# Expert down products turned round, expert sums kept transposed, norms in two groups

**Trace summary.** The page is one execution under the profiler, slowest core; times in us unless marked ns, Lnnn a source line. Parts: engine busy times, 40 slices in busy tenths (PEclk is TensorE's granted clock), DMA queues, the critical chain, the costliest instruction groups (busy, mean ns, idle before and its releaser), DMA issues.

```text
span 958.6 us, 15487 instructions
## 1 busy us (share of the span) xinstructions
PE 792.6 (83%) x6276; PEld 694.5 (72%) x6276; DVE 480.1 (50%) x954; ACT 370.2 (39%) x718; POOL 333.3 (35%) x290
## 2 busy tenths in 40 slices
PE   5775577987699999999947788857999999997646
PEld 3543255655499999999945477647999999996434
DVE  0254459976453222322356455437565555634774
ACT  0121229732144555555420465423444444431220
POOL 0510010994323443343105454335333333301440
PEclk9775788998879999999979999968999999997757
DMA  9400040000002152221040000010123112100000
GB/s 374 145 0 1 1 175 1 1 0 1 0 1 69 64 210 88 89 89 44 2 197 1 1 1 1 2 49 1 67 75 124 67 67 76 58 1 1 3 3 24
DMA packets 9950, 52.10 MB, mean 54 GB/s; under 512 B 2246, under 2 KB 3224, under 8 KB 5784
## 3 DMA queue, kind: packets, MB, share of 16 engines
q1 hardware_dynamic: 9880, 51.12, 14.5%
HBM read 50.56 MB, written 0.56 MB: 53 GB/s over the span
## 4 chain that ended last, share of the span: by engine, by line
PE 68%; DVE 14%; POOL 9%; issue 4%; ACT 4%; DMA 1%; POOLq 0%; SPq 0%; ACTq 0%; DVEq 0%
PE PS L417 45%; PE PS L664 12%; PE PS L825 8%; POOL bc L1000 3%; POOL bc L999 2%; DVE bc L1719 2%; DVE xn L1401 1%; PE PS L427 1%; DMA bc<-w_tok_dram 1%; POOL rstd L955 1%; POOL bc L1030 1%; PE PS L602 1%; DVE st L1387 1%; DVE bc L1735 1%; DVE misc L1738 1%
## 5 line engine op out<-in xcount | busy, mean ns | idle before, releaser
L417 PE MATMUL PS<-bc 32*32 32x68 f32 (+11 forms) x1686 | 138.4, 322 | 49.6 <-DVE bc L1909 14.6
L417 PEld LDWEIGHTS PS<-bc 17*32 17x32 f32 (+8 forms) x1686 | 95.6, 148 | 83.9 <-DVE bc L1909 16.3
L417 PE MATMUL PS<-bc_r 128*128 128x272 f32 x704 | 138.1, 294 | 5.9 <-DVE w_in L1804 5.4
L1010 POOL TENSOR_TENSOR ring_r<-ring,bc_r 128x512 fp32r<-128x512 f32 x64 | 84.0, 1315 | 150.5 <-ACT bc_r L1225 150.5
L1047 POOL TENSOR_TENSOR ring_r<-ring,bc_r 128x768 fp32r<-128x768 f32 x44 | 81.1, 1845 | 137.3 <-ACT bc_r L1314 137.3
L664 PE MATMUL PS<-bc_r 128*119 128x256 f32 (+1 forms) x640 | 123.3, 281 | 0.0
L417 PEld LDWEIGHTS PS<-bc_r 128*128 128x128 f32 x704 | 113.3, 193 | 6.2 <-POOL ring_r L1047 5.6
L1651 DVE TENSOR_TENSOR bc_r<-w_in,bc_r 128x544 fp32r<-128x544 f32 x64 | 46.5, 726 | 139.9 <-ACT bc_r L1241 139.9
L417 PE MATMUL PS<-bc_r,ring_r 128*128 128x272 f32 x352 | 103.5, 294 | 0.0
L417 PE MATMUL PS<-ring_r,bc_r 128*128 128x272 f32 x512 | 101.7, 294 | 0.6 <-issue 0.6
L664 PEld LDWEIGHTS PS<-bc_r 128*119 128x119 f32 (+1 forms) x640 | 94.4, 173 | 0.0
(11 more groups left out here) (260 smaller groups left out, 1456.5 us busy)
## 6 DMA issues: line engine op xcount, KB each, us to landing
ring<-ws_dram SPq DMA_DIRECT2D x11, 1536.0 KB, 6.7
ring<-ws_dram SPq DMA_DIRECT2D x16, 1024.0 KB, 4.9
bc<-w_cat_dram SPq DMA_DIRECT2D x1, 3080.0 KB, 16.7
bc<-w_o_dram SPq DMA_DIRECT2D x2, 1024.0 KB, 14.5
ring<-w_all_dram SPq DMA_DIRECT2D x8, 256.0 KB, 5.3
bc<-patches_dram SPq DMA_DIRECT2D x1, 1632.0 KB
w_in<-w_in_dram SPq DMA_DIRECT2D x1, 1024.0 KB, 5.0
cst<-consts_dram SPq DMA_DIRECT2D x1, 843.5 KB, 4.3
```

The source lines that it names most:

```text
L417: return nc.tensor.matmul(dst, lhsT, rhs, start=start, stop=stop)
L1010: nc.gpsimd.tensor_tensor(lo1[:, q % RING1, :], raw1[:, q % RING1, :], as_f32(hi1[:, q % RING1, :]), ALU.subtract).then_inc(sem("w_lo"), 1)
```

**Starting point.**

| | before |
|---|---|
| median of 3 runs | 960.75 us (958.24 to 961.14) |
| the profiled execution's own time | 960.45 us |
| its span in the trace | 958.6 us |
| PE busy | 792.6 us (83%) |
| DVE busy | 480.1 us (50%) |
| ACT busy | 370.2 us (39%) |
| POOL busy | 333.3 us (35%) |
| chain that ended last: PE, DVE, POOL | 68%, 14%, 9% of the span |
| down products of layer 1 (L664), chain share | 12% |
| down products of layer 2 (L825), chain share | 8% |
| idle time of PE just before L664, before L825 | 0.0 us, 0.0 us |
| HBM traffic over the span | 53 GB/s |

**Task.**

```python
# layer 1: 8 experts, hidden size 1024, two chosen per token, bias b2
scores = relu(x @ Wr + br)
router_weight = softmax(top-2 of scores)          # zero for the rest
h1 = relu(einsum('bsd,edh->ebsh', x, W1) + b1)
y  = einsum('ebsh,ehd->ebsd', h1, W2) + b2
out = einsum('bse,ebsd->bsd', router_weight, y)

# layer 2: 4 reachable experts, hidden size 1408, two chosen per token
h2 = silu(x @ w1[e]) * (x @ w3[e])
y  = h2 @ w2[e]
out = einsum('te,ted->td', cw, y)

# norm ahead of every part
(x - mean) / sqrt(var + 1e-5)
```

**Modification.** The down product now holds a 128 x 128 block of weights and streams 272 tokens of hidden values (two halves, two blocks of output features, three products), so an expert's sums have features on the partitions. DVE (`collect`) multiplies them with a row of token weights that is the same on all partitions, and adds them up in `xT`. The rows are made by TensorE transposes of `rw`, copied by ACT, stored to memory and loaded back on all partitions. When the last expert has ended, TensorE turns the sum back (`back`) and `add_out` adds it to `h`. The bias product of layer 1 moves into `back`. Every norm does tiles 0 to 2 and tiles 3 to 4 as two groups, with two POOL powers, and POOL does the power of `n1f` and `n2f` before any low part of their experts' weights and waits for the last `xn`.

```diff
+EARLY = 3
...
+            def spread_weights(E, stage, rows):
+                row = nc.dram_tensor(f"weight_row_{stage}", (E, TOK), F32).ap()
+                sp.wait_ge(sem("moe_rwT"), 3 * stage)
+                sp.dma_start(row, rwT[0:E, :]).then_inc(sem("st_row"), 16)
+                sp.wait_ge(sem("st_row"), 16 * stage)
+                for e in range(E):
+                    load(rows[e], None, "ld_rw" if e else "ld_rw0", bc(row[e:e + 1, :], [128, TOK]))
...
+                    if g == RING1 // LOADED - 1:
+                        spread_weights(E1, 1, [rwb1[:, e, :] for e in range(E1)])
...
+            def back(stage):
+                for i in range(TILES):
+                    if i == 4:
+                        pe.wait_ge(sem("moe_ev"), 2 * stage - 1)
+                    if stage == 1:
+                        mm(PS[:N[i], i, 0:D], rwT[0:E1, T0[i]:T0[i] + N[i]], w_b2[0:E1, :])
+                for i in range(TILES):
+                    pe.wait_ge(sem("moe_ev"), 2 * stage - (1 if T0[i] + N[i] <= HALF else 0))
+                    for dd in range(KD):
+                        last = nc.tensor.matmul(PS[:N[i], i, 128 * dd:128 * dd + 128], xT[:, dd, T0[i]:T0[i] + N[i]], ident,
+                                                start=stage == 2 and dd == 0, stop=True, skip_group_check=True)
+                    last.then_inc(sem("sum_ps"), 1)
+            def down(C, chunks, offset, w, hidden):
+                for s in range(2):
+                    if C % chunks == 0 and offset + C // chunks >= 1:
+                        pe.wait_ge(sem("moe_acc"), 2 * (offset + C // chunks - 1) + s + 1)
+                    for dd in range(KD):
+                        for a, b in PARTS:
+                            last = mm(sums(dd, s), w[b][:, 128 * dd:128 * dd + 128], half(hidden[a], s),
+                                      C % chunks == 0 and a == b, C % chunks == chunks - 1 and a == LO)
...
-                    for i in range(TILES):
-                        if c == 0 and e >= 1 and i % 2 == 0:
-                            pe.wait_ge(sem("f1_acc"), TILES * (e - 1) + min(i + 2, TILES))
-                        for a, b in PARTS:
-                            last = nc.tensor.matmul(acc(i), h1[:, 2 * (C % SLOTS1) + a, T0[i]:T0[i] + N[i]], w[b],
-                                                    start=c == 0 and i % 2 == 0 and a == b == HI,
-                                                    stop=c == F1C - 1 and a == LO, skip_group_check=True)
...
-                nc.gpsimd.tensor_tensor(rstd[:ROWS, :], var[:ROWS, :], bc(const("mhalf")[:ROWS, :], [ROWS, TILES]),
-                                        ALU.pow).then_inc(sem("norm_rstd"), 1)
+                for z, (a, b) in enumerate(((0, EARLY), (EARLY, TILES))):
+                    pool.wait_ge(sem("norm_var"), 2 * NORMS.index(L) + z + 1)
+                    nc.gpsimd.tensor_tensor(rstd[:ROWS, a:b], var[:ROWS, a:b], bc(const("mhalf")[:ROWS, :], [ROWS, b - a]),
+                                            ALU.pow).then_inc(sem("norm_rstd"), 1)
...
+                rstd_of("n1f")
+                pool.wait_ge(sem("norm_xn"), nth("n1f", TILES - 1))
                 for q in range(C1):
-                    if q == 3:
-                        rstd_of("n1f")
...
+                rstd_of("n2f")
+                pool.wait_ge(sem("norm_xn"), nth("n2f", TILES - 1))
                 for q in range(C2):
-                    if q == 2:
-                        rstd_of("n2f")
...
+            def collect(e, stage, row, last):
+                first = E1 if stage == 2 else 0
+                for s in range(2):
+                    k = 2 * (first + e) + s + 1
+                    dve.wait_ge(sem("moe_y"), k)
...
+                    y = xT[:, :, HALF * s:HALF * (s + 1)]
+                    dst = scaled if e else y
+                    V.tensor_tensor(dst, both(ACC + 2 * s), bc(half(row, s).unsqueeze(1), [128, KD, HALF]), ALU.mult)\
+                        .then_inc(sem("moe_acc"), 1)
+                    if e:
+                        dve.wait_ge(sem("moe_acc"), k)
+                        ins = V.tensor_tensor(y, y, scaled, ALU.add)
...
-                            V.scalar_tensor_tensor(h[:N[i], i, :], PS[:N[i], ACC + i // 2, D * (i % 2):D * (i % 2) + D],
-                                               rw[:N[i], i, e:e + 1], h[:N[i], i, :], ALU.mult, ALU.add)\
-                            .then_inc(sem("f1_acc"), 1)
...
-                norm("n2", h, xn, ("f1_acc", E1 * TILES))
+                add_out("f1", list(range(TILES)), "n2")
...
-                norm("n3", h, xn)
+                add_out("f2", list(range(TILES)), "n3")
```

More of the change, by code:

```diff
@@ L232, in build @@
         assert end <= HEAD
+        (rwb1,), end = carve(BC, end, [(E1, TOK)])
+        assert end <= HEAD
         (lo1, xs1), end = carve(RINGR, 0, [(RING1, W1C), (2 * KD, TOK)])
@@ L240, in build @@
         rwT = w_out[:, :, :].rearrange("p a b -> p (a b)")[:, 0:TOK]
+        xn_flat = xn[:, :, :].rearrange("p a b -> p (a b)")
+        scaled = xn_flat[:, 0:TOK].rearrange("p (d t) -> p d t", d=KD)
+        (rwb2,), end = carve(RING, RING2 * W2C, [(E2 - 1, TOK)])
+        assert end <= 4 * PIECE
+        rwb2 = [rwb2[:, e, :] for e in range(E2 - 1)]
+        rwb2.append(xn_flat[:, TOK:2 * TOK])
         (w_dq, w_dkv, w_uq, w_uk, w_uv, w_o2), end = carve(
@@ L307, in nth_T @@
             return TILES * FED.index(L) + i + 1
-        SUMS = ["f0", "m", "a3"]
+        SUMS = ["f0", "m", "f1", "f2", "a3"]
         def nth_sum(L, i=0):
@@ L317, in down1_over, with sums, row_at @@
             if q % F1C == F1C - 1:
-                engine.wait_ge(sem("f1_y"), TILES * (q // F1C + 1))
+                engine.wait_ge(sem("moe_y"), 2 * (q // F1C + 1))
             else:
-                engine.wait_ge(sem("f1_dn"), q + 1 - (q + 1) // F1C)
+                engine.wait_ge(sem("moe_dn"), q + 1 - (q + 1) // F1C)
         def down2_over(engine, q):
             if q % F2C == F2C - 1:
-                engine.wait_ge(sem("f2_y"), TILES * (q // F2C + 1))
+                engine.wait_ge(sem("moe_y"), 2 * (E1 + q // F2C + 1))
             else:
-                engine.wait_ge(sem("f2_dn"), q + 1 - (q + 1) // F2C)
+                engine.wait_ge(sem("moe_dn"), C1 - E1 + q + 1 - (q + 1) // F2C)
+        def sums(dd, s):
+            return PS[:, ACC + 2 * s + dd, 0:HALF]
+        def row_at(bank, i):
+            return PS[0:E1, bank, HALF + ROWS * (i % 2):HALF + ROWS * (i % 2) + N[i]]
         block = ctx.enter_context(nc.Block())
@@ L388, in _ @@
                     if g == 0:
-                        sp.wait_ge(sem("f1_y"), TILES * E1)
+                        sp.wait_ge(sem("moe_y"), 2 * E1)
                     if g == RING2 // LOADED and stop >= 7:
@@ L400, in _ @@
                          f"ld_g{g % 3}", dram["ws_2"][g])
+                    if g == RING2 // LOADED - 1:
+                        spread_weights(E2, 2, rwb2)
             if stop < 8:
@@ L626, in _, with weight_row @@
                 project_out(3, range(TILES))
-            def acc(i):
-                return PS[:N[i], ACC + i // 2, D * (i % 2):D * (i % 2) + D]
+            def weight_row(E, tiles, banks):
+                for i, b in zip(tiles, banks):
+                    last = nc.tensor.transpose(row_at(b, i)[0:E], rw[:N[i], i, 0:E], ident[:N[i], :N[i]])
+                return last
+            def back(stage):
[18 more added lines that the diff above has]
+                                      C % chunks == 0 and a == b, C % chunks == chunks - 1 and a == LO)
+                    if C % chunks == chunks - 1:
+                        last.then_inc(sem("moe_y"), 1)
+                if C % chunks < chunks - 1:
+                    last.then_inc(sem("moe_dn"), 1)
             if stop >= 4:
@@ L652, in up1 @@
                                           k == 0 and a == b, k == KD - 1 and a == LO)
+                    if C == 4:
+                        pe.wait_ge(sem("moe_rw"), 1)
+                        last = weight_row(E1, range(4), (0, 0, 1, 1))
+                    if C == 5:
+                        last = weight_row(E1, [4], [2])
                     last.then_inc(sem("f1_z"), 1)
                 def down1(C):
-                    e, c = C // F1C, C % F1C
                     pe.wait_ge(sem("f1_h"), C + 1)
-                    w = [v[:, C % RING1, KD * 128:W1C] for v in (hi1, lo1)]
@@ L660, in down1 @@
-                    for i in range(TILES):
-                        if c == 0 and e >= 1 and i % 2 == 0:
-                            pe.wait_ge(sem("f1_acc"), TILES * (e - 1) + min(i + 2, TILES))
-                        for a, b in PARTS:
-                            last = nc.tensor.matmul(acc(i), h1[:, 2 * (C % SLOTS1) + a, T0[i]:T0[i] + N[i]], w[b],
-                                                    start=c == 0 and i % 2 == 0 and a == b == HI,
-                                                    stop=c == F1C - 1 and a == LO, skip_group_check=True)
```

(94 more changed lines are left out.)

**Estimate beforehand.** TensorE was taken to set the time in both expert stages, so matmul time removed comes off the end. Terms 27 + 1 + 10 + 5 - 10 were summed to 33 to 36 us less: 926 us, between 915 and 941.

**Effect.** Run time went down by 2.8%.

| | before | changed |
|---|---|---|
| median | 960.1 us (958.24 to 961.14) | 933.13 us (932.16 to 933.86) |
| ratio to before, 95% interval | | 0.9721 (0.9702 to 0.9739) |
| span of the profiled execution | 958.6 us | 931.0 us |

The account below looks back on a forecast made before the run.

Parts of the forecast that it names:

- Twelve matmuls for fifteen, 27 us: Down product in both expert stages: twelve matmuls in 1.51 us replace 15 in 1.76, 0.25 us a chunk over 64 + 44 chunks.
- five bias products: fp32 bias products leaving the expert loop: about 2 us less.
- seven expert boundaries: Layer 1's experts: second half's sums read about 0.8 us after TensorE wants their banks, 5 us lost.
- five small transposes: Transposes entering with the turned down products: about 1 us more.
- The ends, 5 us: After each stage's last expert, collection, turning back and `add_out` in a row: 2 to 3 us more each, together 5.
- 27 + 1 - 5 - 5: Turned products: 27 us from matmuls, 1 from bias products less transposes, minus 5 for boundaries and 5 for ends.
- POOL's order, 10 us: Norms before both expert stages: POOL's splits behind power and `xn` writes give 6 us at layer 2, some 4 at layer 1.
- Two groups, 5 us: Other seven norms: two groups hide part of a 1.17 us power, about 0.7 us each.
- The rivals: Weight-ring hold-up at both stages or DVE lagging at boundaries: 50 us or more stalls, 975 us; slower given 0.04.
- the store and reload of the weight rows would hold up the weight ring: Both expert stages, same queue: one of two ways to 50 us or more of stalls, 975 us; slower given 0.04.
- DVE cannot follow at the boundaries: Expert boundaries: other way to 50 us or more of stalls in all, 975 us; slower given 0.04.

**Why the prediction was right, and where its terms were off.**

The forecast was 926 us (915 to 941), 34 us less (its terms add up to 33); measured were 933.13, 27 less. The direction and the mechanisms held. The main cause of the outcome is two things that add: the turned down products alone brought 11.2 us, and the work around the norms alone (POOL's power ahead of the weight splits, norms in two groups) 15.3 us, together 26.5 of the 26.8 that both gave.

That they add so closely is in part luck. The attention between the two expert stages, whose products no edit touches, took 131.0 us in the trace before, 134.6 with the products alone, 132.8 with the norm work alone and 132.8 with both. Without this stretch the traces are 14.1, 17.9 and 29.4 us shorter than before, so together the two give 2.7 us less than their sum; 2.5 of that lie in layer 1's experts (207.0 us with both, 204.5 with the products alone).

**Twelve matmuls for fifteen, 27 us: the rate was right.** With 126 ns a matmul the down product takes 1.51 us for 1.76, as forecast from the up product, 0.25 us a chunk. The five bias products that left the loop had taken 3.3 us, where the forecast had 2: in the chain before, three pieces hold four, four and two of their matmuls behind twelve up matmuls, which take 1.50 us by themselves.

```profile
292.24 2.75 PE PS L417 x16
296.76 2.76 PE PS L417 x16
301.30 2.28 PE PS L417 x14
```

So with 64 chunks layer 1's experts should have lost 16 + 3.3 = 19.3 us and lost 9.6; layer 2's, with 44 chunks, should have lost 11.0 and lost 9.4. Of layer 2's missing 1.6 us, 0.8 are longer waits of TensorE for DVE (6.2 us for 5.4) and 0.5 the new transposes; the rest was not traced.

**What came back inside layer 1's stage: the term that was too small.** The prediction allowed 5 us for seven expert boundaries, and about 1 us for five small transposes that enter. The boundaries cost 5.9 us, 1.0 at each of six: the second half's sums were read only behind the addition of the first half, and with both read first TensorE's idle time there was gone and the kernel took 924.28 us. The start cost about 3.7: TensorE waited 2.27 us at the transposes of the router's weights, which DVE had not made yet, and the 24 matmuls behind them took 4.40 us, where 24 take 3.01 later in the same trace. Their granted clock (the sixth figure after the stretch's length, counts in brackets left out) began at 0.50, 1.2 GHz:

```profile
277.63 4.40 PE PS L447 x24
```

```profile
277.30:280.20 2.90, 2.90 (x15) 2.90 (x14) 0.89 (x2) 2.33 (x5) 0.13 (x1) 0.50 0.00 0
```

With the transposes one chunk later the wait was gone and layer 1's experts took 203.1 us for 207.0. The sum 19.3 - 5.9 - 3.7 gives 9.7, and 9.6 were measured. The transposes are the term that was mis-sized: they were priced by their own run time, and the forecast did not ask when their input would be ready.

Two things made that wait. The same transposes before, then with the turned products alone, with POOL's order alone, and with the whole change:

```profile
284.98 0.57 PE L679 MATMUL PS<-cst,misc 119*8 119x119 f32 x4
```

```profile
283.74 0.57 PE L662 MATMUL PS<-cst,misc 119*8 119x119 f32 x4 [1.10 <-DVE misc L1709]
```

```profile
279.20 0.57 PE L679 MATMUL PS<-cst,misc 119*8 119x119 f32 x4 [0.54 <-DVE misc L1646]
```

```profile
276.92 0.72 PE L662 MATMUL PS<-cst,misc 119*8 119x119 f32 x4 [2.27 <-DVE misc L1712]
```

The change puts the transposes ahead of a chunk's down product, where they stood behind it; so TensorE comes to them 11.8 us after the stage's first up product, for 13.9 before. With the products alone, where the stage starts nearly as before (at 270.6 us for 271.1), this makes a wait of 1.10 us. And where the stage starts earlier, the router's arithmetic on DVE, which then runs beside POOL's splits, is through 14.0 us after that first product, for 13.1. The price is not fixed: in the run with both halves read first, whose edit comes later in the stage, the wait was 1.4 us and TensorE ran on at full clock.

**The ends, 5 us.** From the last down product to the first `xn` the changed kernel takes 3.0 and 2.2 us more, as forecast, but only with the norms in groups; with the turned products alone it was 4.7 and 3.0. The products' own net was forecast at 18 us (27 + 1 - 5 - 5). With the products alone the two stages and their ends give 12.1 + 9.2 - 4.7 - 3.0 = 13.6, so the forecast was too high by 4.4; the 11.2 us measured are less still by what the attention took longer, 3.5 us.

**POOL's order, 10 us.** The forecast had 6 us at layer 2's experts and 4 at layer 1's. Alone, the order brought 6.4 us, but not because these were too high: in its trace the first up product stands 5.9 us earlier at layer 1's experts, and the stretch into layer 2's takes 14.2 us for 20.9, 6.7 less. What took some of it away is again the attention between them, 134.5 us for 131.0. POOL's splits did move from the writes of `xn` (1.70 us for 4.67) to the split of `xT` behind them, whose two instructions take 1.47 and 2.78 us in the changed kernel where the kernel before had 0.73 and 1.29; of this TensorE saw a wait of 0.9 us.

**Two groups, 5 us.** By difference of two runs the groups brought 8.9 us. The forecast counted part of the power's 1.17 us, in seven norms. But the groups stand in all nine norms, and they bring more than a shorter power (three columns take 0.88 us for 1.17): the first power starts when three tiles' statistics are ready, and not five. With POOL's order alone, and then with groups as well, the first statistics and the first write of the same norm:

```profile
488.14 0.75 DVE st L1387 x2
...
491.76 0.43 DVE bc L1401
```

```profile
483.57 0.75 DVE st L1389 x2
...
486.36 0.42 DVE bc L1405
```

That is 2.79 us for 3.62, 0.83 less, and from the last down product to the first `xn` both expert stages gain 0.8 in the same way; were it so in all nine, an estimate, it would be 7.5. That order and groups make 15.3 us where 15 were forecast is luck: one came out lower and the other higher.

**The rivals.** That the store and reload of the weight rows would hold up the weight ring did not come: among TensorE's waits in both expert stages none is put down to a DMA. In layer 2's stage the chain does pass through a weight load of 10.81 us, but TensorE is idle for only 0.6 us in the 20 us around its end. That DVE cannot follow at the boundaries came, with 5.9 us and not 50.

**What an untouched stage adds.** The attention's stretch goes from the first `xn` ahead of it to the start of its last output products. In the seven kernels traced here it took 131.0 to 134.6 us, and the kernel before had the shortest. The same 32 matmuls, before and changed, in the timelines, and the busy time around them:

```profile
547.51 3.65 PE L417 MATMUL PS<-bc,w_in 128*119 128x119 f32 x32 [2.43 <-ACT w_in L1265]
```

```profile
533.02 5.23 PE L447 MATMUL PS<-bc,w_in 128*119 128x119 f32 x32 [2.43 <-ACT w_in L1302]
```

```profile
547.50:555.00 7.50, 5.43 (x49) 5.28 (x50) 3.98 (x8) 4.26 (x7) 4.79 (x6) 1.00 0.01 2
```

```profile
533.00:541.00 8.00, 6.01 (x39) 5.86 (x40) 3.97 (x8) 3.27 (x5) 3.99 (x6) 0.79 0.00 0
```

Both follow the same idle time of 2.43 us, but the granted clock is 1.00 in one, 2.4 GHz throughout, and 0.79 in the other, where part of the time runs at 1.2 GHz. The Trainium skill, "TensorE: Matmul & The Clock Gate", section "Part 1: The HAM clock gate (the "warmup" mystery)", says that the point of such a step varies from run to run of one kernel; here each kernel has one trace, so no run shows that, nor whether the medians hold the same differences. What the traces show is 3.65 against 5.23 us for the same work in two kernels. So 1.5 to 3.5 us of a difference between the trace before and another can come from a stage that nobody touched.

**What to carry to other kernels.**

When a stage is bound by TensorE, count matmuls and take the new shape's time from one that already runs; that part of the forecast held here (1.51 us for twelve matmuls, as read from the up product). Then look at the edges, since that is where the gain is lost: who must read PSUM before the next group may write it, and is anything that the next group doesn't need ahead of that read; and does a stage that now starts earlier, runs faster or asks for an input one step sooner find that input ready. Price a small instruction by when its input is ready, and not only by its length. Here two POOL splits ahead of a short power cost their whole length (3.57 us), and the next ones stretched the five DVE writes beside them (4.67 us for 1.70). And before two parts of a change are said to add, compare the stages that neither touches: here one of them moved by up to 3.5 us.

**What the runs showed of the hardware.**

A DVE instruction of 20 elements per partition can last until the POOL instruction that it meets has ended. The timeline of the kernel before, DVE and then POOL:

```profile
655.07 0.18 DVE L1411 TENSOR_TENSOR misc<-misc,cst 119x20 f32<-119x20 f32 x1
...
655.71 4.35 DVE L1415 TENSOR_SCALAR misc<-misc 119x20 f32<-119x20 f32 x1
```

```profile
654.38 5.65 POOL L1045 MEMSET bc<- 128x6656 f32 x1
```

The DVE instruction ends at 660.06 us and POOL's fill at 660.03; elsewhere the same line takes 0.18 us, with twice the elements. Not every DVE instruction is held so: four that began within the same fill, the first line shown among them, took 0.17 or 0.18 us. The Trainium skill, "SBUF — State Buffer", section "SBUF: two separate sides", calls the pair of ports that the two engines share "an **exclusive lock**, not a bandwidth split", for some kinds of DVE instruction; the two ends, 0.03 us apart, agree with a lock. TensorE waits 5.4 us for DVE's work behind it before, and 5.6 in the changed kernel, where the same two instructions meet again. The forecast took TensorE as busy throughout both expert stages, from a stretch of layer 1's; this wait in layer 2's is a cost that the change left in place, and no run here took it away.
